# Routed layer over Strassen products: bias on the copy of P1, GpSimd additions of x, two places more for x

## Chip, cores, metric

One core of one Trainium2 chip runs the whole program. The metric is device time in microseconds (us) of one execution, and the median over executions is compared.

## What is computed

```python
h = einsum('bct,bcd->bdt', x, cond_w[subject]) + cond_b[subject]   # (32*64) x 1024 values, as 2048 rows
dots = softmax(h @ centroids.T / 0.1)                              # 64 clusters
hits = dots > 0.01
query_sel = any(hits, axis=1)                                      # one bit per row
row_sel = any(hits, axis=0)[assignments]                           # one bit per output column
dense = h @ weight.T + bias                                        # 2048 x 1024 x 1024
out = x + where(query_sel[:, None] & row_sel[None, :], dense, 0)   # float32 throughout
```

## The kernel before, in words

The 2048 rows are 16 tiles of 128 rows. A first phase makes h tile by tile: TensorE mixes a tile (`mix`, L944), VectorE adds the conditional bias (`add_cond_bias`, L674), ScalarE rounds it to `y_hi` (`upper`, L521), and VectorE or GpSimd subtracts to `y_lo` (`lower`, L410), since each product is three passes (hi x hi, hi x lo, lo x hi). Two tiles are scored against the centroids at a time (`score(n)`, L963, `turn_scores(n)`, L974; then `centre` and `find_hits` on VectorE). The weight matrix is split likewise (`round_w` on ScalarE L553, `split_w` L415), and differences of its blocks, T1 to T4, are made by VectorE.

The dense product works on pairs of tiles. Pairs 3 and 4 (PLAIN) are multiplied plainly during the first phase; their eight blocks D11 to D22 are biased and kept ("parked", `park`, L727) in the places of h. The other six pairs, in the order 6, 7, 0, 1, 2, 5, go through seven Strassen (Winograd) products each, P1 to P7, of 12 matmuls of 512 columns (`product`, L1032). GpSimd makes the sums S1 to S4 of the left side (L443, L448, L454, L459) and lowers each left operand (`lower_left`, L436) once ScalarE has rounded it (`upper_left`, L615). The products use six PSUM banks in turn, and four cells hold left operands, so an operand is rounded when the product four places earlier is done.

VectorE puts the four output blocks together from the banks. Four of its steps matter here. `keep_e1` (ScalarE, L541) copies P1 to SBUF. `sum_c11` adds the bias to the bank of P2 (L757) and then P1 (L760); `take_ev` (L769), `take_x` (L778) and `take_eu` (L783) form running sums, and `finish_c22`, `finish_c21` and `finish_c12` add them to the banks of P7, P4 and P3, where C21 takes the bias a second way (L797) and `right_of_p5` (L773) serves C22 and C12. `finish` then masks a block (L745) and adds it to x, which has been loaded again to the block's home (L749). The masks come from `query_bits` and `row_bits`. A parked block takes `finish_parked`: mask (L734), then

```python
dve.wait_ge(x_parked_loaded, 16 * PLAIN_FINISHED.index((b, s)) + 16)
dve.wait_ge(masked, ADDED_AT[b, s])
dve.tensor_tensor(at, at, x_parked[:, :], ALU.add).then_inc(added, 1)
```

There is one place for x of parked blocks (`x_parked`) and one for C11 (`late[:, 3, :]`, printed as mix_w), so each load waits for the addition or store before it. SyncE issues loads and stores in one hand-written order. The lists TAKEN and FINISHED say at what count of a semaphore a step of VectorE is done; all engines run in the order in which the code is written. In the steady part, three periods of seven products, VectorE takes in pair s and C11 of the next pair t:

```python
for s, t in ((0, 1), (1, 2), (2, 5)):
    right_of_p5(s)
    finish_parked(*PARKED_LATE[s][0])
    take_ev(s)
    ...
```

Pair 5 comes last; its last product P3 is made in two halves (L1032, then L935 and L938 for each half, and two stores, L401).

## Time and profile before

| what | us |
|---|---|
| median of 3 runs (lowest, highest) | 234.31 (234.03, 234.54) |
| profiled execution, its own time | 235.95 |
| its span in the profile | 234.2 |
| mean granted TensorE clock in it | 0.988 of full speed |

The span is what the hardware profiler recorded, first to last instruction; the execution's time has 1.75 us around it. The profile is one execution, whose own time is 1.64 us above the median, while its span is 0.1 us below that median. In a timeline "x2" merges equal instructions in a row, and the bracket at its end tells how long the engine was idle and who released it. PE is TensorE, DVE VectorE, ACT ScalarE, POOL GpSimd and SP SyncE.

### The profile page before, as it was taken

The numbers are of one execution on the slowest core, as the hardware profiler recorded it, in microseconds if no ns is written. First come the engines' busy times: TensorE is split into PE (matmuls) and PEld (weight loads), VectorE is DVE, ScalarE is ACT, GpSimd is POOL, SyncE is SP. The second block draws the span as 40 slices with busy tenths as digits, with TensorE's granted clock in tenths as the row PEclk, the third lists the DMA queues.
The fourth block names the chain that finished last, engine by engine and source line by source line (L and its number), as shares of the span: only waits on it lengthen the run. The fifth ranks groups of instructions, "written<-read, shape, count | busy, mean of one in ns | idle before, by whom it ended". The sixth has DMA issues, their size and how long they took to land.

```text
span 234.2 us, 3209 instructions
## 1 busy us (share of the span) xinstructions
PE 218.6 (93%) x1164; PEld 187.2 (80%) x1164; DVE 184.3 (79%) x242; ACT 68.6 (29%) x106; POOL 109.8 (47%) x78
## 2 busy tenths in 40 slices
PE   7799999999999999997999996999999999999960
PEld 6689989898888888976778884888888888888850
DVE  7166999996558461477868699999999999999995
ACT  2146563840021000447337221223222222322000
POOL 1444444400000000025894999957959968975000
PEclk9999999999999999999999999999999999999995
DMA  4668999950000000010001305383265456435352
GB/s 141 234 207 294 316 348 382 384 173 0 0 0 3 0 0 0 4 45 0 0 3 45 110 24 179 140 270 141 99 216 173 134 186 217 137 134 179 138 178 90
DMA packets 17184, 31.17 MB, mean 133 GB/s; under 512 B 4176, under 2 KB 4432, under 8 KB 17168
## 3 DMA queue, kind: packets, MB, share of 16 engines
q1 hardware_dynamic: 16560, 29.90, 37.5%
q10 hardware_dynamic: 608, 1.07, 1.5%
q8 instruction: 9, 0.15, 0.3%
q14 instruction: 7, 0.06, 0.1%
HBM read 22.57 MB, written 8.39 MB: 132 GB/s over the span
## 4 chain that ended last, share of the span: by engine, by line
DVE 34%; PE 27%; issue 12%; SPq 9%; POOL 9%; ACT 4%; DMA 4%; DVEq 0%; POOLq 0%; ACTq 0%
PE bank L1017 19%; DVE bank L745 7%; PE bank L944 5%; SPq L277 5%; DVE y_all L734 4%; POOL y_lo L436 4%; DMA mix_w<-cond_w_dram 3%; PE ps_score_t L963 2%; DVE y_all L749 2%; ACT t_hi L553 2%; POOL y_all L454 2%; SPq L273 2%; DVE t_lo L415 2%; SPq L265 2%; DVE bank L797 2%
## 5 line engine op out<-in xcount | busy, mean ns | idle before, releaser
L436 POOL TENSOR_TENSOR y_lo<-y_all,y_hi 128x512 fp32r<-128x512 f32 x32 | 45.4, 1421 | 18.1 <-ACT y_hi L615 18.1
L1032 PE MATMUL bank<-t_hi,y_hi 128*128 128x512 f32 x96 | 37.5, 391 | 2.1 <-issue 2.1
L1032 PE MATMUL bank<-t_lo,y_hi 128*128 128x512 f32 x96 | 37.4, 389 | 0.0
L1032 PE MATMUL bank<-t_hi,y_lo 128*128 128x512 f32 x96 | 37.3, 389 | 0.0
L944 PE MATMUL bank<-mix_w,y_all 128*128 128x128 f32 x256 | 34.6, 293 | 2.3 <-issue 1.9
L944 PEld LDWEIGHTS bank<-mix_w,y_all 128*128 128x128 f32 x256 | 32.6, 206 | 4.1 <-issue 3.1
L615 ACT ACTIVATE y_hi<-y_all 128x512 fp32r<-128x512 f32 x32 | 20.1, 630 | 50.6 <-PE bank L1032 46.7
L443 POOL TENSOR_TENSOR s_keep<-y_all 128x512 f32<-128x512 f32 x6 | 8.7, 1458 | 54.8 <-DVE y_lo L410 54.8
L521 ACT ACTIVATE y_hi<-y_all 128x1024 fp32r<-128x1024 f32 x16 | 16.7, 1057 | 40.6 <-PE bank L1017 23.7
L674 DVE TENSOR_TENSOR y_all<-bank,cond_bias 128x512 f32<-128x512 f32 x32 | 20.5, 682 | 9.7 <-PE bank L944 8.6
L1032 PE MATMUL bank<-B_hi,y_hi 128*128 128x512 f32 (+1 forms) x72 | 27.8, 386 | 0.0
L1032 PE MATMUL bank<-B_lo,y_hi 128*128 128x512 f32 (+1 forms) x72 | 27.6, 384 | 0.0
L1032 PE MATMUL bank<-B_hi,y_lo 128*128 128x512 f32 (+1 forms) x72 | 27.6, 384 | 0.0
L1032 PEld LDWEIGHTS bank<-t_hi,y_hi 128*128 128x128 f32 x96 | 18.0, 188 | 6.6 <-issue 2.9
L1032 PEld LDWEIGHTS bank<-t_hi,y_lo 128*128 128x128 f32 x96 | 18.0, 188 | 3.7
L1032 PEld LDWEIGHTS bank<-t_lo,y_hi 128*128 128x128 f32 x96 | 18.0, 188 | 3.7
L410 POOL TENSOR_TENSOR y_lo<-y_all,y_hi 128x1024 fp32r<-128x1024 f32 x5 | 12.0, 2393 | 19.2 <-ACT y_hi L521 19.2
L1017 PE MATMUL bank<-B_hi,y_hi 128*128 128x512 f32 x48 | 18.7, 390 | 0.0
L1017 PE MATMUL bank<-B_lo,y_hi 128*128 128x512 f32 x48 | 18.7, 390 | 0.0
L1017 PE MATMUL bank<-B_hi,y_lo 128*128 128x512 f32 x48 | 18.7, 389 | 0.0
L745 DVE SCALAR_TENSOR_TENSOR bank<-bank,query_bits,cond_bias 128x512 int32<-128x512 int32 x23 | 17.5, 759 | 0.8
L727 DVE TENSOR_TENSOR y_all<-bank,cond_bias 128x512 f32<-128x512 f32 x8 | 5.5, 688 | 15.6 <-PE bank L1017 15.6
(99 smaller groups left out, 409.4 us busy)
## 6 DMA issues: line engine op xcount, KB each, us to landing
y_all<-x_dram SPq DMA_DIRECT2D x15, 512.0 KB, 6.7
out_dram<-y_all SPq DMA_DIRECT2D x25, 256.0 KB, 2.1
y_all<-x_dram SPq DMA_DIRECT2D x20, 256.0 KB, 3.1
b_raw<-ffn_w_dram SPq DMA_DIRECT2D x4, 1024.0 KB, 7.8
x_parked<-x_dram SPq DMA_DIRECT2D x8, 256.0 KB, 3.0
mix_w<-x_dram SPq DMA_DIRECT2D x6, 256.0 KB, 2.9
out_dram<-mix_w SPq DMA_DIRECT2D x6, 256.0 KB, 2.0
mix_w<-cond_w_dram SPq DMA_DIRECT2D x32, 16.0 KB, 4.3
```

The lines of the kernel that those rows point to most:

```text
L277: sp.dma_start(mix_w[h * C:(h + 1) * C, i, h * D:(h + 1) * D], cond_w[bass.ds(subject, 1), :, :].rearrange("a c d -> (a c) d")).then_inc(m ...
L410: eng.tensor_tensor(y_lo[i // 2 % 2][:, k, :, :], y_all[:, i, :, :], y_hi[i // 2 % 2][:, k, :, :].bitcast(F32), ALU.subtract).then_inc(sig ...
L436: pool.tensor_tensor(lo, left_source(product), hi.bitcast(F32), ALU.subtract).then_inc(left_lo, 1)
L443: pool.tensor_tensor(s1_keep[:, :, :], y_half(2 * s + 1, 0), y_half(2 * s + 1, 1), ALU.add).then_inc(s_made["S1"], 1)
L521: act.activation(y_hi[i // 2 % 2][:, i % 2, :, :], y_all[:, i, :, :], ACT.Copy).then_inc(y_hi_ready, 1)
L615: act.activation(left_parts(product)[0], left_source(product), ACT.Copy).then_inc(left_hi, 1)
L674: add = dve.tensor_tensor(y_half(i, h), bank[:, :].rearrange("p (c r) -> p c r", r=P), cond_bias[:, i * P:(i + 1) * P].unsqueeze(1).to_bro ...
L734: dve.scalar_tensor_tensor(out=bits(at), in0=bits(at), scalar=query_bits[:, i:i + 1], in1=row_bits[:, columns], op0=ALU.bitwise_and, op1=A ...
L745: dve.scalar_tensor_tensor(out=bits(at), in0=bits(at), scalar=query_bits[:, i:i + 1], in1=row_bits[:, columns], op0=ALU.bitwise_and, op1=A ...
L944: mm = pe.matmul(mix_banks[i % 2][c // HC][:, (c % HC) * P:(c % HC + 1) * P], x_tile(i)[:, c * P:(c + 1) * P], mix_w[:, i, :], start=True, ...
L1017: mm = pe.matmul(plain_bank(b, s)[:, :], a[:, c, :], w, start=(c == 0 and m == 0), stop=(c == FC - 1 and m == 2))
L1032: mm = pe.matmul(bank[:, columns], a[:, c, :], b[:, c, columns], start=(c == 0 and m == 0), stop=(c == HC - 1 and m == 2))
```

## The change

What it does, by parts:

1. `keep_e1` on ScalarE is gone. VectorE's new `take_e1(s)` adds the bias to P1 while copying it, so every block built on it has the first half of the bias; L757 and L797 go. C12 and C22 need the second half in its place, so the difference of the halves is written once over the second half (`bias_diff`, after the last `park`), and `take_w5` adds that.
2. `finish_parked` becomes `mask_parked` on VectorE and `add_parked` on GpSimd. The masks stand elsewhere in VectorE's order.
3. In the last pair the additions of x to C22 and C21 and the addition of `rest` (the part of C12 without P3) go to GpSimd. VectorE's masks for them write to free places (`more[:, 1, :]`, `x_parked`).
4. `cent_parts` now lies over the place that four early tensors share, and a new tensor `more` gives two places for x: C11 and the parked blocks each alternate between two. The first use of the new ones waits for the last score. SyncE's order follows.
5. `lower` of tiles 12 and 14 goes from VectorE to GpSimd, ahead of its S1 of pair 6.
6. The four bias rows are spread over four banks early, and ScalarE copies them before it rounds the centroids; `lower(1)` stands one step earlier.

```diff
@@ DVE: P1, P2, parked
-                dve.tensor_tensor(bank, bank, ffn_bias[:, 0:BANK], ALU.add).then_inc(taken, 1)
-                dve.wait_ge(taken, TAKEN_AT["B2", s])
-                dve.wait_ge(e1_kept, KEPT_AT[s])
+            def take_e1(s):
+                n = PAIR_ORDER.index(s)
+                if n >= 3:
+
+                    dve.wait_ge(taken, TAKEN_AT["C12", PAIR_ORDER[n - 3]])
+                dve.tensor_tensor(e1_of(s), product_of("P1", s), ffn_bias[:, 0:BANK], ALU.add).then_inc(taken, 1)
...
-                                         op0=ALU.bitwise_and, op1=ALU.bitwise_and).then_inc(masked, 1)
-                dve.wait_ge(x_parked_loaded, 16 * PLAIN_FINISHED.index((b, s)) + 16)
-                dve.wait_ge(masked, ADDED_AT[b, s])
-                dve.tensor_tensor(at, at, x_parked[:, :], ALU.add).then_inc(added, 1)
+                                         op0=ALU.bitwise_and, op1=ALU.bitwise_and).then_inc(parked_masked, 1)
...
-                dve.tensor_tensor(bank, bank, ffn_bias[:, 0:BANK], ALU.add).then_inc(taken, 1)
                 finish(bank, "C21", s)
...
-            lower(dve, 12, y_lo_even)
+            dve.wait_ge(parked_ready, 4 * len(PLAIN))
+            dve.tensor_tensor(ffn_bias[:, BANK:2 * BANK], ffn_bias[:, BANK:2 * BANK], ffn_bias[:, 0:BANK],
+                              ALU.subtract).then_inc(bias_diff, 1)
             lower(dve, 13, y_lo_odd)
             add_cond_bias(14)
-            lower(dve, 14, y_lo_even)
@@ POOL
+            pool.wait_ge(y_lo_even, 6)
+            lower(pool, 12, y_lo_even)
+            lower(pool, 14, y_lo_even)
...
+            def add_parked(b, s):
+                turn = PLAIN_FINISHED.index((b, s))
+                pool.wait_ge(parked_masked, turn + 1)
+                pool.wait_ge(x_parked_loaded[turn % 2], 16 * (turn // 2 + 1))
+                pool.tensor_tensor(parked(b, s), parked(b, s), x_for_parked(b, s), ALU.add).then_inc(parked_added, 1)
...
+                if p == "P3" and s in PARKED_LATE:
+                    add_parked(*PARKED_LATE[s][0])
+                if p == "P5" and before in PARKED_LATE:
+                    add_parked(*PARKED_LATE[before][1])
...
+            pool.wait_ge(rest_ready, 1)
+            pool.wait_ge(again_loaded["C12"][1], 16 * (len(PAIR_ORDER) // 2))
+            pool.tensor_tensor(home("C12", 5), home("C12", 5), e1_of(5), ALU.add).then_inc(rest_ready, 1)
+            add_late("C22", 0, more[:, 1, :])
+            add_late("C21", 1, x_parked[:, :])
@@ SP, the end
-            store("C22", 5)
-            store("C21", 5)
+            for n, b in enumerate(("C22", "C21")):
+                rows, columns = rows_of(b, 5)
+                sp.wait_ge(late_added, n + 1)
+                sp.dma_start(out_rows[rows, columns], home(b, 5)).then_inc(stored[b], 16)
```

How the rows stand now, at three places. Line numbers are those of each kernel. First VectorE, from `take_x(6)` through the split of T4 (1024 elements wide) to C11 of pair 0. Before:

```order
L778 TENSOR_TENSOR mix_w<-bank,y_all 128x512
L773 TENSOR_TENSOR bank<-bank,cond_bias 128x512
L769 TENSOR_TENSOR y_all<-bank,mix_w 128x512
L778 TENSOR_TENSOR mix_w<-bank,y_all 128x512
L415 TENSOR_TENSOR t_lo<-b_raw,t_hi 128x1024
L734 SCALAR_TENSOR_TENSOR y_all<-y_all,query_bits,cond_bias 128x512
L738 TENSOR_TENSOR y_all<-y_all,x_parked 128x512
L415 TENSOR_TENSOR t_lo<-b_raw,t_hi 128x1024
L757 TENSOR_TENSOR bank<-bank,cond_bias 128x512
L760 TENSOR_TENSOR bank<-bank,mix_w 128x512
```

Now:

```order
L812 TENSOR_TENSOR mix_w<-bank,y_all 128x512
L807 TENSOR_TENSOR bank<-bank,cond_bias 128x512
L766 SCALAR_TENSOR_TENSOR y_all<-y_all,query_bits,cond_bias 128x512
L803 TENSOR_TENSOR y_all<-bank,mix_w 128x512
L812 TENSOR_TENSOR mix_w<-bank,y_all 128x512
L433 TENSOR_TENSOR t_lo<-b_raw,t_hi 128x1024
L789 TENSOR_TENSOR mix_w<-bank,cond_bias 128x512
L433 TENSOR_TENSOR t_lo<-b_raw,t_hi 128x1024
L766 SCALAR_TENSOR_TENSOR y_all<-y_all,query_bits,cond_bias 128x512
L794 TENSOR_TENSOR bank<-bank,mix_w 128x512
```

The mask of D11 (L766) stands ahead of the first half of T4 and its addition has left; the copy of P1 (L789) stands between the halves, and the mask of D12 behind them.

Second GpSimd in the same stretch, from S1 of pair 0 (L443, now L467) to the lowering of P3's left operand of pair 6. Before:

```order
L443 TENSOR_TENSOR s_keep<-y_all 128x512
L436 TENSOR_TENSOR y_lo<-y_all,y_hi 128x512
L448 TENSOR_TENSOR y_all<-y_all 128x512
L436 TENSOR_TENSOR y_lo<-y_all,y_hi 128x512
L454 TENSOR_TENSOR y_all<-y_all 128x512
L436 TENSOR_TENSOR y_lo<-y_all,y_hi 128x512
```

Now:

```order
L467 TENSOR_TENSOR s_keep<-y_all 128x512
L454 TENSOR_TENSOR y_lo<-y_all,y_hi 128x512
L460 TENSOR_TENSOR y_all<-y_all,x_parked 128x512
L472 TENSOR_TENSOR y_all<-y_all 128x512
L454 TENSOR_TENSOR y_lo<-y_all,y_hi 128x512
L460 TENSOR_TENSOR y_all<-y_all,more 128x512
L478 TENSOR_TENSOR y_all<-y_all 128x512
L454 TENSOR_TENSOR y_lo<-y_all,y_hi 128x512
```

Two additions of x (L460) stand among the lowerings, one ahead of that for P4 of pair 7 and one behind it.

Third the end on VectorE, in before from the mask of C22 of pair 5 to the two halves of C12. Before:

```order
L745 SCALAR_TENSOR_TENSOR bank<-bank,query_bits,cond_bias 128x512
L749 TENSOR_TENSOR y_all<-y_all,bank 128x512
L924 SCALAR_TENSOR_TENSOR mix_w<-mix_w,query_bits,cond_bias 128x512
L928 TENSOR_TENSOR y_all<-y_all,mix_w 128x512
L795 TENSOR_TENSOR bank<-bank,y_all 128x512
L797 TENSOR_TENSOR bank<-bank,cond_bias 128x512
L745 SCALAR_TENSOR_TENSOR bank<-bank,query_bits,cond_bias 128x512
L749 TENSOR_TENSOR y_all<-y_all,bank 128x512
L935 SCALAR_TENSOR_TENSOR bank<-bank,query_bits,cond_bias 128x256
L938 TENSOR_TENSOR y_all<-y_all,bank 128x256
L935 SCALAR_TENSOR_TENSOR ps_score<-ps_score,query_bits,cond_bias 128x256
L938 TENSOR_TENSOR y_all<-y_all,ps_score 128x256
```

Now, from the sum of C22 on (L962), and in the second list what GpSimd does last:

```order
L962 TENSOR_TENSOR bank<-bank,mix_w 128x512
L965 SCALAR_TENSOR_TENSOR mix_w<-mix_w,query_bits,cond_bias 128x512
L968 SCALAR_TENSOR_TENSOR more<-bank,query_bits,cond_bias 128x512
L972 TENSOR_TENSOR bank<-bank,y_all 128x512
L974 SCALAR_TENSOR_TENSOR x_parked<-bank,query_bits,cond_bias 128x512
L980 SCALAR_TENSOR_TENSOR bank<-bank,query_bits,cond_bias 128x256
L984 TENSOR_TENSOR y_all<-y_all,bank 128x256
L980 SCALAR_TENSOR_TENSOR ps_score<-ps_score,query_bits,cond_bias 128x256
L984 TENSOR_TENSOR y_all<-y_all,ps_score 128x256
```

```order
L551 TENSOR_TENSOR y_all<-y_all,mix_w 128x512
L547 TENSOR_TENSOR y_all<-y_all,more 128x512
L547 TENSOR_TENSOR y_all<-y_all,x_parked 128x512
```

Three additions have left VectorE for GpSimd (L551 and L547), and one bias addition (L797) is gone.

## Rows read from the trace of the kernel before

**Rows 1.** Page of before, part 1: busy time, share of the span, instructions
```profile
PE 218.6 (93%) x1164; PEld 187.2 (80%) x1164; DVE 184.3 (79%) x242; ACT 68.6 (29%) x106; POOL 109.8 (47%) x78
```
**Rows 2.** Who waited for whom, TensorE: us in total, times, longest
```profile
PE bank L1032 <- issue: 2.1, 1, 2.1
PE ps_score L974 <- ACT scores_t L527: 1.2, 1, 1.2
PE bank L944 <- DMA mix_w<-cond_w_dram: 0.5, 1, 0.5
```
**Rows 3.** Timeline of TensorE: start us, us, instruction, [idle before <- releaser]
```profile
143.96 0.47 PE L1032 MATMUL bank<-t_hi,y_hi 128*128 128x512 f32 x1 [2.12 <-issue]
149.50 0.39 PE L1032 MATMUL bank<-B_hi,y_hi 128*128 128x512 f32 x1
222.94 0.28 PE L1032 MATMUL bank<-B_hi,y_hi 128*128 128x256 f32 x1
225.69 0.28 PE L1032 MATMUL ps_score<-B_hi,y_lo 128*128 128x256 f32 x1
```
**Rows 4.** Timeline of VectorE, last stretch
```profile
220.50 0.69 DVE L773 TENSOR_TENSOR bank<-bank,cond_bias 128x512 f32<-128x512 f32 x1
231.24 0.42 DVE L938 TENSOR_TENSOR y_all<-y_all,ps_score 128x256 f32<-128x256 f32 x1
```
**Rows 5.** VectorE groups, 143.8 to 220 us: busy us, mean ns of one
```profile
L738 DVE TENSOR_TENSOR y_all<-y_all,x_parked 128x512 f32<-128x512 f32 x7 | 10.3, 1466 | 0.7
L734 DVE SCALAR_TENSOR_TENSOR y_all<-y_all,query_bits,cond_bias 128x512 int32<-128x512 int32 x7 | 8.7, 1245 | 0.0
L797 DVE TENSOR_TENSOR bank<-bank,cond_bias 128x512 f32<-128x512 f32 x5 | 3.5, 699 | 0.2
```
**Rows 6.** Timeline of VectorE and GpSimd, 135.8 to 146 us
```profile
138.17 1.78 DVE L734 SCALAR_TENSOR_TENSOR y_all<-y_all,query_bits,cond_bias 128x512 int32<-128x512 int32 x1
140.05 1.60 DVE L738 TENSOR_TENSOR y_all<-y_all,x_parked 128x512 f32<-128x512 f32 x1
141.57 2.29 DVE L415 TENSOR_TENSOR t_lo<-b_raw,t_hi 128x1024 fp32r<-128x1024 f32 x1
137.12 2.28 POOL L436 TENSOR_TENSOR y_lo<-y_all,y_hi 128x512 fp32r<-128x512 f32 x1
144.97 1.29 POOL L436 TENSOR_TENSOR y_lo<-y_all,y_hi 128x512 fp32r<-128x512 f32 x1
```
**Rows 7.** Busy time by window: the last of the three periods
```profile
186.54:205.58 19.04, 19.04 (x86) 15.77 (x85) 18.13 (x23) 4.91 (x8) 15.54 (x13) 1.00 0.51 166
```
**Rows 8.** Timeline of VectorE, ScalarE and GpSimd, 96 to 127 us
```profile
97.86 2.36 DVE L410 TENSOR_TENSOR y_lo<-y_all,y_hi 128x1024 fp32r<-128x1024 f32 x2 [0.46 <-ACT y_hi L521]
102.55 1.23 DVE L410 TENSOR_TENSOR y_lo<-y_all,y_hi 128x1024 fp32r<-128x1024 f32 x1 [1.13 <-ACT y_hi L521]
130.39 0.69 DVE L749 TENSOR_TENSOR mix_w<-mix_w,bank 128x512 f32<-128x512 f32 x1 [2.21 <-DMA mix_w<-x_dram]
105.01 1.06 ACT L521 ACTIVATE y_hi<-y_all 128x1024 fp32r<-128x1024 f32 x1 [2.49 <-DVE y_all L674]
121.61 0.58 ACT L541 ACTIVATE mix_w<-bank 128x512 f32<-128x512 f32 x1
107.88 1.73 POOL L436 TENSOR_TENSOR y_lo<-s_keep,y_hi 128x512 fp32r<-128x512 f32 x1 [6.21 <-ACT y_hi L615]
126.58 3.33 POOL L436 TENSOR_TENSOR y_lo<-y_all,y_hi 128x512 fp32r<-128x512 f32 x2 [3.02 <-ACT y_hi L615]
```
**Rows 9.** Page of before, part 5: lowering of whole tiles on GpSimd, busy and mean
```profile
L410 POOL TENSOR_TENSOR y_lo<-y_all,y_hi 128x1024 fp32r<-128x1024 f32 x5 | 12.0, 2393 | 19.2 <-ACT y_hi L521 19.2
```
**Rows 10.** SyncE: loads of x (L304), two in a row, the last two stores
```profile
DMA to landing us min/median/max: 2.5/3.1/5.9
142.62 0.84 SPq L304 DMA_DIRECT2D y_all<-x_dram  x2
230.83 1.19 SPq L401 DMA_DIRECT2D out_dram<-y_all  x2
```

189 lines of the change are left out of this document (103 added, 86 removed).

## Prediction

> **What bounds the kernel now.** The page's busy times come first: TensorE is busy 93% of the span, VectorE 79%, GpSimd 47% [rows 1]. A share says nothing of a stage, so the second view is TensorE's list of waits, and it is short: 2.1 us at one product, 1.2 us at turning the scores of pair 6, 0.5 us for a load early on [rows 2]. The third is TensorE's timeline. After the wait of 2.12 us that ends at 143.96, where P4 of pair 6 waits for the low half of T4, nothing is missing: P3 of pair 6 starts at 149.50, P3 of pair 5 at 222.94, which is 27 products at 2.72 us, and the last matmul ends at 225.69 + 0.28 = 225.97 [rows 3]. So up to 226 the end is set by TensorE, that is by when P3 of pair 6 may start.
>
> From there on VectorE sets it. It takes P5 of pair 5 at 220.50, though TensorE had finished that product at 222.94 - 3 x 2.72 = 214.8: a lag of 5.7 us. Its last addition ends at 231.66 [rows 4], the span at 234.2, so store and ending take 2.5 us. There are thus two places for a gain: the start of P3 of pair 6, and the 5.7 us from TensorE's end to VectorE's.
>
> **The lag of VectorE.** In the busy stretch each parked block costs a mask of 1.25 us and an addition of 1.47 us on the mean, and each C21 a bias addition of 0.70 [rows 5]. The change takes two additions and one bias addition out of a period: 2 x 1.47 + 0.70 = 3.6 us. The copy of P1 with the bias takes the place of the bias addition on P2, both one instruction with a bank for input, so it costs nothing.
>
> The durations hold a second fact. VectorE's mask takes 1.78, its addition 1.60 and a 1024-wide split 2.29 where GpSimd works at the same time, and GpSimd's subtraction of 512 takes 2.28 beside them and 1.29 where it is free [rows 6]. The ends interlock: VectorE's 138.17 + 1.78 is 139.95, about 0.55 after GpSimd's 137.12 + 2.28 = 139.40. An instruction whose inputs both lie in SBUF waits for the other engine's whole instruction; those that read a bank don't. The Trainium skill, SBUF — State Buffer, section Who interferes with whom, calls this an exclusive lock on a shared port, taken by whoever starts first; the trace agrees.
>
> VectorE keeps two masks per period; should each wait a whole 1.29 for GpSimd, that is up to 1 us more. The period of 19.04 us holds 18.13 busy on VectorE and the next instruction starts without a gap [rows 7]; it would be at 15 to 16 us of work. The lag is gone long before pair 5.
>
> **GpSimd in the periods.** It has 11 instructions in a period (two more in the count lie over the window's edges) and is busy 15.54 us [rows 7], 1.41 each. With two additions it has 13. At 1.41 that is 18.3 us, at 1.29 with two waits of 0.6 for masks 18.0, under 19.04. Operands are rounded four products ahead, so a lateness of some us is absorbed. Cost 0; the cover is 0.7 to 1 us per period.
>
> **The start of P3 of pair 6.** This is where I expect the change to give something back. Four steps.
>
> (a) Before, VectorE lowers tiles 12 and 13 by 97.86 + 2.36 = 100.22 [rows 8], as TensorE comes to score them. Now GpSimd lowers tile 12; a whole tile takes it 2.39 us [rows 9], from 97.8, when ScalarE has rounded it, to 100.2, and VectorE's tile 13 waits behind it until 101.3. Scoring starts 1.1 us late. The wait of 1.2 for turning the scores [rows 2] pays for it: ScalarE copied them only after rounding tile 15, at 105.01 + 1.06, since VectorE lowered tile 14 (with its wait 2.4 us, [rows 8]) between the additions for 14 and 15. That lowering has left. P2 of pair 6 starts within 0.3 of before. On VectorE the two halves of T1 now meet a busy GpSimd, so the last hits come about 0.9 late, and P2 of pair 7, which waits for them, too.
>
> (b) Tile 14 was rounded by 102.55 [rows 8] and is now 1.1 later, so GpSimd lowers it from 103.6 to 106.0, then makes S1 of pair 6, which waits for VectorE's tile 15, until 108.4; ScalarE rounds (0.6), and its first left operand starts at 109.1 in place of 107.88 [rows 8]: 1.2 late. The sums and operands behind it follow. ScalarE, without its copy of P1 (0.58 long, 0.5 net), wins 0.5, so GpSimd's pair of operands of 126.58 [rows 8] starts 0.7 late.
>
> (c) From there to the operand of P3 of pair 6, which ended at 144.97 + 1.29 = 146.26 [rows 6], GpSimd has two additions more, 2 x 1.29 = 2.6, and is no longer held by VectorE's addition, about 0.5. It ends at 146.26 + 0.7 + 2.6 - 0.5 = 149.1.
>
> (d) TensorE would come to P3 of pair 6 at 149.50 - 2.12 + 0.9 = 148.3 by its own line, as T4 is out of the way: VectorE's mask and addition ahead of the second half (1.78 + 1.60, [rows 6]) have left, a copy of 0.7 has come in, and the half that ended at 143.86 ends near 142, before P4 wants it at 142.7. The later of 148.3 and 149.1 counts. P3 of pair 6 starts at 149.1, **0.4 us earlier**, and TensorE ends at 225.6.
>
> Bounds of this term: with no delay from scores and GpSimd, -2.1; with two more waits of 1.1 each behind splits of T3 and T4, the like of which rows 6 shows, +1.8. I take -0.4, as rows 6 has each of the waits in it once.
>
> **The end.** P7 of pair 5 is ready at 222.94 - 2.72 - 0.4 + 0.15 = 220.0. `take_eu` (0.7) frees the place of x for C12, at 220.7. SyncE issues that load, which lands after 2.5 to 3.1 us [rows 10]; I take 2.9, 223.6. GpSimd is idle and waiting; its three additions at 1.29 end at 227.5. VectorE's masks for them (five instructions of 0.7 to 0.85 from 220.7, 224.8) come in time, and C12's second half on VectorE, 0.49 + 0.42 after 225.6, ends at 226.6. So C21 on GpSimd is last, and SyncE, in order, issues C21 at 227.5 and the two halves of C12 after it, at 0.42 each, as two loads in a row take 0.84 [rows 10]. The last is issued at 228.4, where before it was issued behind 231.66. With the same 2.5 behind it the span ends at 230.9. Bounds: the load at 2.5 (-0.4); the load at 4.5, between median and longest landing of 5.9, and stores that crowd (+2).
>
> **At nothing:** the second place for C11. VectorE's wait of 2.21 at 130.39 for that load [rows 8] goes, but VectorE then waits for S4 from GpSimd, now 0.7 later. The early bias rows and `lower(1)` are covered by the loads, for which TensorE waits 0.5 at tile 8 whatever came before [rows 2]. The more loads in flight: places alternate, each load has half a period.
>
> **Sum:** 230.9 against the span of 234.2 is -3.3, of which 0.4 lie at P3 of pair 6 and 2.9 at the end. The execution profiled took 235.95 with 1.75 around its span; the median of the runs is 234.31. I take the difference from that: **231.0 us**.
>
> **Rivals.** A measurement of this kernel can tell some 0.2% (0.5 us) from no change.
>
> 1. GpSimd is less of a limit than in (b) and (c): hits and operands come on time, the 2.12 goes whole. For it: GpSimd has waits for ScalarE of 3.02 and 6.21 in front of two rows of rows 8. Against: from 126.58 on it had none. 234.31 - 2.1 - 2.9 - 0.3 = 229.0. Chance 10%.
> 2. The front gives more back than it gets: tile 13 behind tile 12, hits late by 2 and GpSimd at the upper bound. P3 of pair 6 at +1.8 in place of -0.4: 231.0 + 2.2 = 233.2. Chance 9%.
> 3. Moving between these two engines frees nothing. The Trainium skill, Perfetto Trace Analysis, section Optimizing Scalar/DVE Operations, warns that offloading between VectorE and GpSimd might not help as they share a read port. As a mechanism of this kernel: each mask, split and SBUF addition waits for a GpSimd that is now never idle, and VectorE's lag stays. It needs 3.6 us of waits in a period from two masks, where one wait is at most 1.3. Time 233.9 to 234.5. Chance 4%.
> 4. Slower: GpSimd becomes the bound of the periods. From 19.04 / 13 = 1.47 us per instruction on, TensorE waits for left operands. At 1.60, halfway from 1.29 to what it takes beside VectorE, a period is 20.8, three of them 5.2 longer: 231.0 + 5.2 = 236.2. Against: the mean was 1.41 with four instructions of VectorE in its way, and now two. Chance 4%.
>
> **Numbers.** The forecast, 229.9 to 232.2 by its own bounds, has 73%. The four rivals have 27%. The range 229.4 to 232.9 leaves out rival 1's and 2's outer halves and 3 and 4. Faster by over 0.2%: the forecast and rivals 1 and 2, 92%; within 0.2%: rival 3, 4%; slower: rival 4, 4%.
>
> **What would show it.** In the new profile: TensorE's 2.1 us at P4 of pair 6 is gone and a wait of some 0.5 to 1 for GpSimd's `y_lo` stands at P3 of pair 6 in its place; VectorE has idle time in front of `take_w5` in each period, and takes P5 of pair 5 within 0.3 us of its end; GpSimd is busy 95% from 127 to 155 and has 17 to 18.5 us of 19 in a period; score of pair 6 starts near 101.3; GpSimd's last addition ends near 227.5, 1 us after VectorE's. Wrong it is if TensorE waits for `y_lo` in the later periods, if VectorE still takes P5 of pair 5 late, or if the last store is issued by then behind VectorE's halves and not behind GpSimd.

## The result, and the profile after

| what | before | changed |
|---|---|---|
| median of 20 runs each, same chip (lowest, highest), us | 235.41 (233.89, 238.79) | 233.16 (231.83, 235.66) |
| ratio, 95% interval | | 0.9917 (0.9894, 0.994) |
| profiled execution, its own time | 235.95 | 232.98 |
| its span | 234.2 | 231.2 |
| mean granted TensorE clock in it | 0.988 | 0.983 |

The change makes the kernel 0.83% faster, 1.95 us. The forecast was 3.3 us (234.31 to 231.0), and its range of 229.4 to 232.9 ends 0.26 us under the value measured. Medians here are over all executions and ratios over those within 1.5% of the fastest of their kernel, so a ratio and the quotient of two medians need not agree. Two more measurements of the same changed kernel further down give ratios of 0.9936 and 0.9944, so the gain is some 1.3 to 2 us, 40 to 60% of what was forecast. Before's own median lay at 235.2 to 235.7 each time, 0.9 to 1.4 us over the three runs that the forecast started from.

The two profiled executions differ by 2.97 us in their own times, the medians by 2.25. Before's profiled execution lay 0.54 us above its median and the changed kernel's 0.18 below, and that they flatter the change is a part of the story.

Page of after, part 1 (for [rows 1]), and the busy time in the same stretch as [rows 7]; the columns are the engines PE, PEld, DVE, ACT, POOL, then granted clock, DMA share and GB/s:

```profile
PE 218.1 (94%) x1164; PEld 187.0 (81%) x1164; DVE 168.8 (73%) x224; ACT 65.5 (28%) x100; POOL 125.3 (54%) x91
...
186.54:205.58 19.04, 19.04 (x86) 15.77 (x85) 13.44 (x20) 4.43 (x7) 17.29 (x14) 1.00 0.45 151
```

In a period VectorE is busy 13.4 us where it was 18.1, GpSimd 17.3 where it was 15.5, and TensorE has no gap. So the rival by which GpSimd bounds the periods did not come, nor the one by which VectorE gets nothing.

Who waited for whom on TensorE, in us in total, times, longest (for [rows 2]):

```profile
PE ps_score_t L1009 <- issue: 1.9, 2, 1.3
PE bank L990 <- issue: 1.4, 1, 1.4
PE ps_score_t L1138 <- DVE hits L718: 1.2, 1, 1.2
...
PE ps_score L1020 <- ACT scores_t L573: 1.1, 1, 1.1
PE bank L990 <- DMA mix_w<-cond_w_dram: 0.6, 1, 0.6
PE bank L1074 <- POOL y_lo L454: 0.5, 1, 0.5
```

The 2.1 us ahead of P4 of pair 6 are gone. In their place stand 1.3 us at the score of pair 6 (the longest "issue"), 1.2 for the last hits (0.2 before), 0.5 for GpSimd's `y_lo` at P3 of pair 6, and 1.1 for ScalarE's copy of the scores. That last line looks like the one in [rows 2] and isn't it: it lies at 36.99 us, at the turn of pair 2's scores, where before had no wait. The timelines show all five in order of time:

```profile
36.99 0.66 PE L1020 MATMUL ps_score<-fold,scores_t 128*128 128x64 f32 x4 [1.08 <-ACT scores_t L573]
...
102.21 0.36 PE L1009 MATMUL ps_score_t<-y_hi,cent_parts 128*128 128x256 f32 x1 [1.30 <-issue]
...
117.38 0.38 PE L1138 MATMUL ps_score_t<-ones_col,hits 128*64 128x1 bf16 x7 [1.20 <-DVE hits L718]
...
149.39 0.47 PE L1074 MATMUL bank<-B_hi,y_hi 128*128 128x512 f32 x1 [0.46 <-POOL y_lo L454]
...
225.69 0.28 PE L1074 MATMUL ps_score<-B_hi,y_lo 128*128 128x256 f32 x1
```

P3 of pair 6 starts at 149.39, against 149.50 in [rows 3], and the last matmul ends at 225.97, to the hundredth as before. All of the 3.0 us between the two spans lies behind TensorE's end. That end, on VectorE, GpSimd and SyncE (for [rows 4]):

```profile
214.97 0.70 DVE L807 TENSOR_TENSOR bank<-bank,cond_bias 128x512 f32<-128x512 f32 x1 [0.44 <-PE bank L1074]
...
223.88 1.29 POOL L551 TENSOR_TENSOR y_all<-y_all,mix_w 128x512 f32<-128x512 f32 x1 [6.85 <-DMA y_all<-x_dram]
225.13 1.28 POOL L547 TENSOR_TENSOR y_all<-y_all,more 128x512 f32<-128x512 f32 x1
226.36 1.26 POOL L547 TENSOR_TENSOR y_all<-y_all,x_parked 128x512 f32<-128x512 f32 x1
226.60 0.42 DVE L984 TENSOR_TENSOR y_all<-y_all,ps_score 128x256 f32<-128x256 f32 x1
...
226.43 1.56 SPq L412 DMA_DIRECT2D out_dram<-y_all  x2
228.04 0.92 SPq L417 DMA_DIRECT2D out_dram<-y_all  x2
```

VectorE takes P5 of pair 5 at 214.97, as TensorE delivers it, where [rows 4] had 220.50. GpSimd has waited 6.85 us for the load of x, adds three times, and its last addition ends at 227.62, 0.6 us behind VectorE's last at 227.02. The store of C21 waits for it, and C12's two stand behind that one on SyncE. The span ends 5.2 us after TensorE's last matmul, where in before it was 8.2.

The stretch around T4 of pair 6 (for [rows 6]):

```profile
136.83 2.24 DVE L433 TENSOR_TENSOR t_lo<-b_raw,t_hi 128x1024 fp32r<-128x1024 f32 x1
138.99 0.68 DVE L789 TENSOR_TENSOR mix_w<-bank,cond_bias 128x512 f32<-128x512 f32 x1
139.59 1.71 DVE L433 TENSOR_TENSOR t_lo<-b_raw,t_hi 128x1024 fp32r<-128x1024 f32 x1
141.22 1.77 DVE L766 SCALAR_TENSOR_TENSOR y_all<-y_all,query_bits,cond_bias 128x512 int32<-128x512 int32 x1
...
137.94 2.27 POOL L454 TENSOR_TENSOR y_lo<-y_all,y_hi 128x512 fp32r<-128x512 f32 x1
140.18 2.27 POOL L460 TENSOR_TENSOR y_all<-y_all,x_parked 128x512 f32<-128x512 f32 x1
142.41 1.74 POOL L472 TENSOR_TENSOR y_all<-y_all 128x512 f32<-128x512 f32 x1
...
147.85 1.28 POOL L454 TENSOR_TENSOR y_lo<-y_all,y_hi 128x512 fp32r<-128x512 f32 x1
```

T4's second half ends at 141.30 instead of 143.86. The two engines take turns: each instruction whose inputs lie in SBUF ends 0.5 to 1.2 us behind the other engine's last, and the copy of P1 at 138.99, which reads a bank, takes its plain 0.68. By the Trainium skill, SBUF — State Buffer, section Who interferes with whom, the two engines share a port pair that one of them holds at a time. These rows agree, with 2.27 beside VectorE for a lowering of 512 that takes 1.28 at 147.85, where no instruction of VectorE with both inputs in SBUF runs beside it.

Of what was put at nothing, the second place for C11 did what it should: VectorE has no wait for a load at 130 us. In its place it waits for S4 from GpSimd, 2.43 us where before had 0.52, as the prediction said in kind. A wait for a load of x stands later. Both cost nothing at the end, since VectorE has time:

```profile
132.56 0.69 DVE L803 TENSOR_TENSOR y_all<-bank,mix_w 128x512 f32<-128x512 f32 x1 [2.43 <-POOL y_all L483]
...
154.66 0.69 DVE L778 TENSOR_TENSOR y_all<-y_all,bank 128x512 f32<-128x512 f32 x1 [2.23 <-DMA y_all<-x_dram]
```

### The profile page after: what moved, and what is told of

It reads as the page before. It is cut to its first block, busy times and chain, and to the rows that moved or that the text cites. A ratio compares the mean times of both kernels' runs of the same rounds, so it can differ in the third digit from the quotient of the medians.

```text
span 231.2 us, 3200 instructions
## 1 busy us (share of the span) xinstructions
PE 218.1 (94%) x1164; PEld 187.0 (81%) x1164; DVE 168.8 (73%) x224; ACT 65.5 (28%) x100; POOL 125.3 (54%) x91
## 4 chain that ended last, share of the span: by engine, by line
PE 62%; POOL 17%; DVE 7%; ACT 5%; issue 5%; DMA 1%; POOLq 1%; DVEq 0%; ACTq 0%
PE bank L1074 31%; PE bank L1059 19%; PE bank L990 7%; POOL y_lo L454 5%; DVE y_all L706 3%; PE ps_score_t L1009 3%; POOL s_keep L467 2%; POOL y_all L478 2%; POOL y_lo L428 2%; DVE y_lo L428 2%; POOL y_all L472 2%; PE ps_score L1085 2%; ACT y_hi L567 2%; ACT t_hi L591 2%; POOL y_all L460 2%
## 5 line engine op out<-in xcount | busy, mean ns | idle before, releaser
L428 POOL TENSOR_TENSOR y_lo<-y_all,y_hi 128x1024 fp32r<-128x1024 f32 x7 | 16.7, 2381 | 76.0 <-ACT y_hi L567 76.0
L990 PE MATMUL bank<-mix_w,y_all 128*128 128x128 f32 x256 | 34.1, 292 | 1.9 <-issue 1.4
L567 ACT ACTIVATE y_hi<-y_all 128x1024 fp32r<-128x1024 f32 x16 | 16.7, 1057 | 41.9 <-PE bank L1059 23.7
L1009 PE MATMUL ps_score_t<-y_hi,cent_parts 128*128 128x256 f32 x64 | 16.3, 292 | 2.1 <-issue 1.9
L428 DVE TENSOR_TENSOR y_lo<-y_all,y_hi 128x1024 fp32r<-128x1024 f32 x9 | 14.5, 1621 | 4.5 <-ACT y_hi L567 4.5
```

The source lines that it names most:

```text
L428: eng.tensor_tensor(y_lo[i // 2 % 2][:, k, :, :], y_all[:, i, :, :], y_hi[i // 2 % 2][:, k, :, :].bitcast(F32), ALU.subtract).then_inc(sig ...
L567: act.activation(y_hi[i // 2 % 2][:, i % 2, :, :], y_all[:, i, :, :], ACT.Copy).then_inc(y_hi_ready, 1)
L990: mm = pe.matmul(mix_banks[i % 2][c // HC][:, (c % HC) * P:(c % HC + 1) * P], x_tile(i)[:, c * P:(c + 1) * P], mix_w[:, i, :], start=True, ...
L1009: mm = pe.matmul(ps_score_t[:, 0:2 * P].rearrange("p (k r) -> p k r", r=P), cent_parts[:, c, :, :].rearrange("p a k -> p (a k)"), y[:, :, ...
```

## Experiments

The kernels were measured in four groups. The four kernels of a group share a chip and the runs of before. Before's medians in the groups were 235.47, 235.35, 235.24 and 235.68.

### The two kernels again

Before, unedited:

> The kernel before, unchanged, against itself. Theory A (the profiled execution of before, 235.95 with a span of 234.2, was a long one of its kind, and the sum of the prediction is 0.7 us too large because it was made against it): the spans of these executions scatter around 233.5, and few reach 234.2. Theory B (the execution was typical, and the change really saves less than its two traces show side by side): the spans lie around 234.2. Ratio 1.000 within 0.3% by both.

Ratio 0.9994 (0.9971 to 1.0018). The spans of the twelve executions have their middle at 233.65 us and three of them reach 234.2, so theory A holds: the execution that the sum was made against was a long one, by some 0.5 us. The changed kernel, unedited, in the second and the fourth group:

> The changed kernel once more, to see how its executions differ. Theory A (in the changed kernel TensorE sets the end, so a stretch of half clock in the busy part shows in the time in full, where before it was hidden by VectorE's lag of 5.7 us; a stretch early on, while loads set the pace, costs nothing): if the profiled execution has a stretch of half clock of 3.4 us behind 100 us, TensorE's last matmul ends about 1.7 us later than in the first trace of the change (225.97) and the span is 1.7 us longer (232.9); with none there, 231.2. Rival (the front differs between executions, by when loads land): the start of the scores of pair 6 differs by more than 0.5 us between the two traces of the changed kernel, and the time with it, whatever the clock.

> The changed kernel again, unedited, to compare with on the same chip. Expected from its two earlier medians (233.16 and 234.44, before 235.4): ratio 0.991 to 0.994. Last matmul ends between 225.9 and 228.5 in the profile, by the number of half-clock stretches.

234.44, 0.9936 (0.9903 to 0.9969), and 233.95, 0.9944 (0.9907 to 0.998). What these give beside the ratios is more executions to look at, and they are not alike. TensorE's clock falls to half, 1.2 GHz, for stretches of 3.4 or 6.8 us, in one execution here, in another there:

| execution | at half clock ahead of the last matmul, us | score of pair 6 | last matmul ends | span | behind it |
|---|---|---|---|---|---|
| before, first | none | 100.32 | 225.97 | 234.2 | 8.2 |
| before, second | 7.8-11.2, 144.3-147.7 | 100.02 | 227.29 | 233.6 | 6.3 |
| changed, first | 8.4-15.2 | 102.21 | 225.97 | 231.2 | 5.2 |
| changed, second | 7.8-14.6, 38.5-41.9, 120.4-123.8 | 103.86 | 228.49 | 233.8 | 5.3 |
| changed, third | 8.8-15.7, 36.1-39.6, 121.5-124.9 | 104.34 | 229.02 | 234.2 | 5.2 |

In the first two rows TensorE's lateness does not reach the end of before: its last matmul is 1.3 us later and its span 0.6 shorter, as VectorE is behind anyway. In the changed kernel the span follows TensorE's end at 5.2 to 5.3 each time. Its second execution ends 2.5 us later on TensorE than the first; 1.65 of that is there at the score of pair 6 and 0.87 comes behind it, so theory A and the rival on the front each hold in part. The execution that the forecast was made on has no such stretch, and 8.2 behind the last matmul where the other has 6.3.

Half clock alone doesn't order the times, though. Of the changed kernel's twenty executions in the result, nine had a mean granted clock of 0.981 to 0.984 and took 232.93 to 233.36 us, five had 0.998 or 0.999 and took 234.20 to 234.53, and two had 0.969 and took 235.46 and 235.66. No execution of the kind with 0.998 has a profile, so why those with the most clock are 1 us slower than the nine is open.

### Does each kernel hide a late TensorE?

Six more matmuls ahead of P5 of pair 1, in before and in the changed kernel, into a bank that is written again:

```diff
             for p, s in PRODUCTS[4:-1]:
+                if (p, s) == ("P5", 1):
+                    operands_ready(p, s)
+                    pe.wait_ge(masks_ready, 3)
+                    for _ in range(6):
+                        pe.matmul(ps_score[:, :], left_parts((p, s))[0][:, 0, :], w_hi[RIGHT[p]][:, 0, :], start=True, stop=True)
                 whole_product(p, s)
```

> The kernel before with six matmuls of 512 columns more on TensorE, into a bank that is free, ahead of P5 of pair 1 (near 173 us): 6 x 0.2275 = 1.37 us of delay put in on purpose; their result is overwritten. Theory A (before, VectorE's lag of 5.7 us hides what TensorE loses, so lateness of TensorE, from the clock or the front, costs nothing up to some 3 us): TensorE ends 1.4 us later, the span is the same, ratio 0.998 to 1.002. Rival (lateness of TensorE counts in both kernels alike): 1.4 us slower, ratio 1.006.

> The changed kernel with the same six matmuls at the same place. Theory A (in the changed kernel TensorE sets the end): 1.4 us slower than the change, whatever the rest of the execution does; time from the start of the scores of pair 6 to TensorE's end 125.2 where it was 123.8 in the two traces without half clock there. Rival (GpSimd or VectorE sets the pace in the periods): less than 0.7 us.

> The changed kernel with six more 512-column matmuls ahead of P5 of pair 1 (into a bank that is written again; nothing else changes). At full clock they are 6 x 0.227 = 1.36 us. Theory (in the changed kernel nothing hides TensorE's lateness): median 1.2 to 1.6 us over that of r_after2, last matmul to span's end stays 5.2 to 5.3. Rival (VectorE or GpSimd still hide it, as before's lag did, where the same six cost 0.9993 of the time): under 0.4 us over r_after2, and last matmul to span's end shorter by a microsecond.

Before: 234.48, ratio 0.9993 (0.9957 to 1.0029). 1.36 us would be 0.6%, outside the interval: hidden. The changed kernel in the third group gave six executions, five from 236.51 to 237.01 and one of 232.83, too far apart for a ratio. In the fourth: 235.99, 0.9981 (0.9944 to 1.0018), beside 0.9944 (0.9907 to 0.998) and 233.95 without the six, which is +0.9 us by the ratios, whose intervals overlap, and +2.0 by the medians.

Executions of like mean clock tell it better. With the six matmuls four of the five at 0.980 or 0.981 took 234.56 to 234.65 us (the fifth 237.05), and the three of the changed kernel at 0.983 or 0.984 in the same group 233.04 to 233.44: 1.1 to 1.6 us apart. In before there is no such shift: with the six, seven at 0.980 or 0.981 took 233.47 to 234.38 and 236.52 to 236.94, and without them six at 0.979 to 0.981 took 234.40 to 234.74 and 236.33 to 236.57.

The profile of the changed kernel with the six pairs well with that of the result, as this execution too has the clock at half in 8.5 to 15.4 alone. TensorE's and SyncE's ends:

```profile
102.38 0.36 PE L1009 MATMUL ps_score_t<-y_hi,cent_parts 128*128 128x256 f32 x1 [1.30 <-issue]
...
227.24 0.28 PE L1074 MATMUL ps_score<-B_hi,y_lo 128*128 128x256 f32 x1
...
229.73 0.91 SPq L417 DMA_DIRECT2D out_dram<-y_all  x2
```

The score is 0.17 later than in after's profile, the last matmul 1.55 and the last store 1.69: all of the 1.36 us reaches the end. One thing speaks against a simple picture. Of before's two executions with a stretch at 144 us, the one with the six matmuls ends 1.5 us later (span 235.1 against 233.6, both 6.3 behind the last matmul), so before has nothing left to hide with once such stretches have used it up. VectorE's timeline there agrees: it waits for TensorE at P2 of the next pair, in that one of before's three executions alone,

```profile
187.92 0.70 DVE L757 TENSOR_TENSOR bank<-bank,cond_bias 128x512 f32<-128x512 f32 x1 [1.02 <-PE bank L1032]
```

and again for 0.57 us a period later. What the median shows is then the executions that had room.

### Undoing the early bias rows (part 6)

First `lower(1)` put back behind the addition for tile 2; then the four bias rows one behind each tile on TensorE and their copies between ScalarE's roundings too; then also the two banks in turn, so that `score(0)` no longer waits for the fourth copy, which undoes all of part 6:

```diff
             add_cond_bias(1)
-            lower(dve, 1, y_lo_odd)
             add_cond_bias(2)
+            lower(dve, 1, y_lo_odd)
@@ second, PE
-            spread_bias(0)
...
             mix(0, range(HC))
+            spread_bias(0)
...
             mix_next(1)
+            spread_bias(1)
@@ third, PE
-            pe.wait_ge(bias_kept, 4)
             score(0)
```

> The changed kernel with one swap undone: lower(1) again after the conditional bias of tile 2 on VectorE. Theory A (the swap makes tile 2 late, so that GpSimd's lowering of tile 2 meets VectorE's of tile 3, and this delay of some 0.6 us runs on to the wait of 1.1 us at TensorE for the scores at 37 us): that wait falls to 0.4 or less, park of D22 of pair 4 moves from 97.4 to about 96.8, and the time is 0.4 to 0.9 us (0.2 to 0.4%) below that of the change. Rival (the delay comes from the early bias rows or from when the loads land): no difference, within 0.2 us.

> The changed kernel with the whole of part 6 undone: the bias rows one by one behind the tiles as before, on TensorE and ScalarE, and lower(1) as before. Theory A (only the swap of lower(1) costs): the same as that swap alone, within 0.2 us. Rival (the bias rows at the very start, which leave TensorE with fewer columns between 5 and 9 us, are what makes the granted clock fall to half for some 7 us there): no stretch of half clock at 8 to 15 us in any execution, mean granted clock 0.998 in every one, and 0.3 to 0.6 us faster than the swap alone.

> The changed kernel with the whole of part 6 undone: the bias rows use two banks in turn as before, one behind each tile, lower(1) where it was, and score(0) no longer waits for all four bias copies (earlier run e_front kept that wait and the four banks). Theory (the early part is not free): score of pair 6 starts at 100.0 to 100.6 in place of 102.2 to 103.9, half-clock time at the start is at most 3.4 us in place of 6.8, and the median is 0.5 to 1.2 us under that of the changed kernel on the same chip, ratio to before 0.986 to 0.990. Rival (the lateness at the start has nothing to do with part 6, each execution has its own): start of the score within the spread of the changed kernel, ratio 0.990 to 0.994 like it.

233.01, 0.9881 (0.9857 to 0.9905); 232.81, 0.9904 (0.9874 to 0.9934); 232.11, **0.9864 (0.983 to 0.9898)**. The third stands beside 0.9944 for the changed kernel on the same chip: part 6 costs 0.8%, some 1.8 us by the medians (the two intervals are apart, but only just: 0.9898 and 0.9907). Beside the 0.9917 of the result it is 0.5%, 1.2 us, and there the intervals overlap by a hair (0.9898 and 0.9894). Single steps of it can't be ranked by the ratios, as the intervals of the first two overlap; the trace of the first says more, below. The expectation of the second calls it the whole of part 6, but it keeps the four banks and the wait ahead of `score(0)`; its rival, by which no stretch of half clock would be left at the start, did not come (7.7 to 11.1 in its profile). The start of both, first the changed kernel, in windows of 6 to 12 and 12 to 16 us (columns as above) and in the timelines:

```profile
6.00:12.00 6.00, 5.01 (x20) 3.67 (x21) 1.49 (x4) 1.59 (x4) 2.84 (x1) 0.70 0.72 234
12.00:16.00 4.00, 4.00 (x23) 4.00 (x23) 1.66 (x3) 1.82 (x3) 2.10 (x1) 0.60 0.77 258
...
19.21 0.36 PE L1009 MATMUL ps_score_t<-y_hi,cent_parts 128*128 128x256 f32 x1 [0.25 <-DVE y_lo L428]
...
22.59 2.29 DVE L428 TENSOR_TENSOR y_lo<-y_all,y_hi 128x1024 fp32r<-128x1024 f32 x1 [1.12 <-ACT y_hi L567]
...
21.43 2.36 POOL L428 TENSOR_TENSOR y_lo<-y_all,y_hi 128x1024 fp32r<-128x1024 f32 x1 [5.18 <-ACT y_hi L567]
...
36.57 0.36 ACT L573 ACTIVATE scores_t<-ps_score_t 128x256 f32<-128x256 f32 x1
```

and with all of part 6 undone:

```profile
6.00:12.00 6.00, 4.99 (x26) 4.46 (x27) 1.63 (x4) 1.12 (x2) 2.85 (x1) 0.72 0.67 232
12.00:16.00 4.00, 4.00 (x29) 3.27 (x29) 2.71 (x5) 2.84 (x4) 2.37 (x1) 1.00 0.76 254
...
21.33 1.23 DVE L428 TENSOR_TENSOR y_lo<-y_all,y_hi 128x1024 fp32r<-128x1024 f32 x1 [1.12 <-ACT y_hi L567]
...
34.28 0.36 ACT L573 ACTIVATE scores_t<-ps_score_t 128x256 f32<-128x256 f32 x1
...
100.10 0.36 PE L1009 MATMUL ps_score_t<-y_hi,cent_parts 128*128 128x256 f32 x1 [1.30 <-issue]
...
224.48 0.28 PE L1076 MATMUL ps_score<-B_hi,y_lo 128*128 128x256 f32 x1
```

Two things are to be seen. The clock: in both the first window has it at about 0.7, but with the early bias rows it stays at half until 15.2, with TensorE mixing all the while, and else it is back from 11.5. Of the ten profiles of kernels with early bias rows in this study, eight have the 6.8 us and two none; of the eight of kernels without them, none has 6.8, five have 3.4 and three none. And the order on VectorE: tile 3 is lowered while GpSimd lowers tile 2 and takes 2.29 us instead of 1.23; VectorE is then 2.3 us behind, ScalarE's copy of pair 2's scores comes 2.3 us later (36.57 against 34.28), and TensorE waits 1.08 for it. Score of pair 6 starts 2.1 us sooner without part 6, and the last matmul ends at 224.76, 1.2 sooner. In between this execution has a stretch at half clock (117.3 to 120.7) that the changed kernel's has not.

The first of the three kernels shows the order by itself, in an execution with the same stretch of 8.4 to 15.2:

```profile
22.03 1.22 DVE L428 TENSOR_TENSOR y_lo<-y_all,y_hi 128x1024 fp32r<-128x1024 f32 x1 [1.13 <-ACT y_hi L567]
...
36.04 0.66 PE L1020 MATMUL ps_score<-fold,scores_t 128*128 128x64 f32 x4 [0.39 <-ACT scores_t L573]
...
101.25 0.36 PE L1009 MATMUL ps_score_t<-y_hi,cent_parts 128*128 128x256 f32 x1 [1.30 <-issue]
```

With `lower(1)` put back, tile 3's lowering takes 1.22 again, the wait for the scores is 0.39, as theory A had it, and score of pair 6 starts 0.96 sooner. So about half of what part 6 costs at that place is this one swap. For the stretch at the start there is a pair too, if a less clean one: the kernel without the late additions (below) has the same front as the changed one and an execution without the stretch, and its score starts at 100.75 instead of 102.21. Starts of this score spread within a kernel, however, by 2.1 us over three executions of the changed one, and the first kernel under Together, with the bias rows behind the tiles, has it at 102.31. So 2.1 us is what two traces show and not the cost of part 6; that is the ratio's 0.5 to 0.8%.

### The lowerings of tiles 12 and 14 back on VectorE (part 5)

```diff
@@ POOL
-            pool.wait_ge(y_lo_even, 6)
-            lower(pool, 12, y_lo_even)
-            lower(pool, 14, y_lo_even)
@@ DVE
+            lower(dve, 12, y_lo_even)
...
+            lower(dve, 14, y_lo_even)
```

> The changed kernel with part 5 undone: lower of tiles 12 and 14 back on VectorE. Theory A (step (a) and (b) of the prediction: GpSimd's lowering of tile 12 makes scoring of pair 6 1.1 us late, the hits 1 us late and GpSimd's chain 1.2 us late): scoring of pair 6 starts with the end of the mixes (101.0), the wait of 1.2 us for the hits shrinks to 0.4, the wait for scores at TensorE returns with 1.2, P3 of pair 6 starts 0.7 to 1.0 us earlier, and the time is 0.6 to 1.0 us below the change. Rival (the move pays, as VectorE has splits to make there): 0.5 us slower than the change.

233.05, 0.9911 (0.9878 to 0.9944). On TensorE the waits trade places:

```profile
100.68 0.36 PE L1007 MATMUL ps_score_t<-y_hi,cent_parts 128*128 128x256 f32 x1 [0.26 <-issue]
106.74 0.66 PE L1018 MATMUL ps_score<-fold,scores_t 128*128 128x64 f32 x4 [1.17 <-ACT scores_t L569]
...
117.57 0.67 PE L1136 MATMUL ps_score_t<-ones_col,hits 128*64 128x1 bf16 x16 [0.15 <-DVE hits L714]
```

1.04 less at the score, 1.05 less at the hits, 0.2 less at the score of pair 7, and 1.17 more at the turn, which is 1.1 us less in the profile. The ratio doesn't show it beside 0.9917 for the change.

### The late additions (part 3), and their order

First GpSimd's last three additions removed, with VectorE doing them as in before. Second, C22 ahead of `rest` on GpSimd, since its inputs are there while the load for C12 is still on its way:

```diff
@@ POOL, first kernel
-            pool.tensor_tensor(home("C12", 5), home("C12", 5), e1_of(5), ALU.add).then_inc(rest_ready, 1)
-            add_late("C22", 0, more[:, 1, :])
-            add_late("C21", 1, x_parked[:, :])
@@ DVE, first kernel
+            dve.tensor_tensor(home("C22", 5), home("C22", 5), bank, ALU.add).then_inc(late_added, 1)
...
+            dve.tensor_tensor(last, last, rest, ALU.add).then_inc(rest_ready, 1)
...
+            dve.tensor_tensor(home("C21", 5), home("C21", 5), bank, ALU.add).then_inc(late_added, 1)
@@ POOL, second kernel
+            add_late("C22", 0, more[:, 1, :])
             pool.wait_ge(rest_ready, 1)
...
-            add_late("C22", 0, more[:, 1, :])
             add_late("C21", 1, x_parked[:, :])
```

> The changed kernel with part 3 undone: in the last pair VectorE adds x to C22, rest to C12 and x to C21 itself, in the banks, and GpSimd does nothing there. Theory A (once VectorE has no lag, it needs no help at the end; GpSimd's three additions wait for the load of C12 and end 1 us after VectorE's last): the last addition ends 1.5 to 2 us after TensorE's last matmul, the span 0.3 us shorter to 0.2 longer than the change, ratio against it 0.999 to 1.001. Rival (part 3 carries a part of the gain, as three instructions of 0.69 leave the engine that ends last): 1.0 to 2.0 us slower than the change.

> The changed kernel with GpSimd's last three additions and VectorE's masks for them in another order: C22 first, while the load for C12 is under way, then rest, then C21. Theory A (the end is the chain of take_eu of pair 5, the load of x for C12, three additions on GpSimd, three stores in order): the last addition on GpSimd ends 1.1 to 1.3 us earlier, within 0.3 of VectorE's last one, and the span is 0.7 to 1.1 us shorter than the change. Rival (what ends last is VectorE's second half of C12 and its store): no change, within 0.2 us.

233.37, 0.9924 (0.9896 to 0.9952): as good as the changed kernel, whose ratio in this group was 0.9936. The span ends 5.2 us behind the last matmul in both. VectorE without its lag can do these additions itself; its last one ends at 227.3, 2.7 us behind TensorE's 224.57, where 1.5 to 2 was expected. The new order: 233.93, 0.9891 (0.9856 to 0.9926), an interval that overlaps the changed kernel's, and 4.6 us behind the last matmul, 0.6 less:

```profile
225.24 1.73 POOL L547 TENSOR_TENSOR y_all<-y_all,more 128x512 f32<-128x512 f32 x1 [5.74 <-DVE more L966]
226.93 1.29 POOL L552 TENSOR_TENSOR y_all<-y_all,mix_w 128x512 f32<-128x512 f32 x1
228.18 1.27 POOL L547 TENSOR_TENSOR y_all<-y_all,x_parked 128x512 f32<-128x512 f32 x1
```

TensorE's last matmul ended at 228.43 there. GpSimd's first addition comes 3.2 us ahead of that instead of 2.1.

### The additions to parked blocks back on VectorE (part 2)

`add_parked` on VectorE right behind the mask, the two places for x kept.

```diff
@@ POOL
-            add_parked("D11", 3)
...
-            add_parked("D12", 3)
...
-                    add_parked(*PARKED_LATE[s][0])
...
@@ DVE, mask_parked
+                turn = PLAIN_FINISHED.index((b, s))
+                dve.wait_ge(x_parked_loaded[turn % 2], 16 * (turn // 2 + 1))
+                dve.wait_ge(parked_masked, turn + 1)
+                dve.tensor_tensor(at, at, x_for_parked(b, s), ALU.add).then_inc(parked_added, 1)
```

> The changed kernel with the additions of x to parked blocks back on VectorE, right behind each mask (the masks stay where the change puts them). Theory A (the prediction's steps (b) to (d): GpSimd's two additions among its lowerings make P3 of pair 6 wait; VectorE without the bias addition and without the lag would carry its own additions): no wait for GpSimd's y_lo at P3 of pair 6, TensorE ends 0.5 us earlier than the change, VectorE is busy 18 of 19 us in a period but takes P5 of pair 5 within 2 us of its end; time 0 to 0.6 us below the change. Rival (the additions on GpSimd are what takes VectorE's lag away): the lag is back at 3 us or more, 2 us slower than the change.

233.56, 0.9903 (0.9865 to 0.994), the same as with them on GpSimd (0.9936, 0.9903 to 0.9969). The wait of 0.46 at P3 of pair 6 is gone and the last matmul ends at 225.73; behind it stand 5.7 us. The period of [rows 7], and VectorE at P5 of pair 5:

```profile
186.54:205.58 19.04, 19.04 (x86) 15.77 (x85) 18.17 (x24) 4.43 (x7) 15.78 (x11) 1.00 0.46 151
...
215.41 0.69 DVE L799 TENSOR_TENSOR bank<-bank,cond_bias 128x512 f32<-128x512 f32 x1
```

VectorE has no wait in that period, as in before (18.17 us busy; the rest lies between instructions), because it is still catching up, and it takes that product at 215.41, 0.7 us behind its end. It comes to the P5 of the four last pairs at 163.25, 180.21, 197.78 and 215.41, so a round of its own work takes 17.0 to 17.6 us where in before it took 18.1 to 19.0, and against TensorE's 19.04 that is enough. The rival, by which the additions on GpSimd are what takes the lag away, did not come.

### Together

First the bias rows behind each tile (four banks, as in the second kernel on part 6) with the new order. Then also the additions to D11 and D12 of pair 3 behind the lowerings for P6 of pair 0 and P2 of pair 1, with SyncE's stores and loads for them later too, and tiles 12 and 14 on VectorE. Then the same with all of part 6 undone.

```diff
@@ POOL, second and third kernel
-            add_parked("D11", 3)
...
+                if (p, s) == ("P6", 0):
+                    add_parked("D11", 3)
+                if (p, s) == ("P2", 1):
+                    add_parked("D12", 3)
```

> The changed kernel with part 6 undone (the front as before) and the last additions of GpSimd reordered (C22, rest, C21). Theory A (the two effects are apart and add up): scores of pair 6 start by 100.8, TensorE's end to the end of the span 4.6 us instead of 5.2, time 1.3 to 2.0 us below the change, 232.0 or less in the median on the scale of 235.4 for before.

> As the one before, and in addition lower of tiles 12 and 14 back on VectorE, and GpSimd's additions for D11 and D12 of pair 3 later, behind its operands P6 of pair 0 and P2 of pair 1, with SyncE's stores and loads for them later too. Theory A (prediction's steps (a) to (c): GpSimd's lowering of tiles and its two early additions make P3 of pair 6 wait): the wait for hits at 116 us falls from 1.2 to 0.2, no wait for y_lo at P3 of pair 6, from the end of the mixes to TensorE's last matmul 1.0 to 1.6 us less than in the change; time 0.8 to 1.6 us below the kernel with the front and the order alone. Rival (moving the lowering back costs VectorE what it saves): no difference between the two.

> e_best3 with the two banks and without the wait ahead of score(0), so all of part 6 is undone there. Theory: the wait for the fourth bias copy ahead of score(0) costs some tenths that scores and mixes pass on, so 0 to 0.4 us under e_best3 (231.33, ratio 0.9823), ratio 0.980 to 0.983. Rival: e_front and e_best3 had all of it already, no difference: 0.982 to 0.985. A ratio of 0.988 or more would say that e_best3's single result was luck.

232.23, 0.9884 (0.9831 to 0.9936); 231.33, 0.9823 (0.9779 to 0.9867); 231.72, 0.9768 (0.9717 to 0.982), six executions each, those of the last from 229.02 to 234.90. The last two are not told apart: by medians 231.33 and 231.72 against 235.24 and 235.68 beside them, 1.7% under before, and twice what the change brings.

## Why the forecast missed

**Where the 2.16 us between 231.0 and 233.16 lie.** 1.10 are in the start value: the median of three runs was 234.31, that of twenty is 235.41. 0.72 are in the executions profiled, before's 0.54 above its median and the changed kernel's 0.18 below, while the sum took the whole difference of such spans off a median. 0.33 are in the sum itself, 3.3 against the 2.97 between the two profiled executions. From 235.41 the forecast would have been 232.1, and a range moved by the same 1.10 would have held 233.16. That the sum fits the two profiles so well is in part luck: the last matmul was forecast at 225.6, and it ended at 225.97 with part 6 and at 224.76 without, so the term of part 6 was too low and the rest ahead of it too high.

**The bound and the lag (right, but not by the parts that were priced).** VectorE takes P5 of pair 5 as it is delivered, and the end behind TensorE shrank from 8.2 to 5.2; the forecast had 8.2 to 5.3 (230.9 - 225.6). GpSimd's last addition was expected at 227.5 and ended at 227.62.

The price was wrong in its parts. 2.94 of the 3.6 us per period were the two additions that leave VectorE, and with both back on it the lag is 0.7 us, 5.7 us stand behind the last matmul and the ratio is the same. With the late additions back the 5.2 stand. Both at once were not put back, and which of the other parts (the bias addition of 0.70 per period, the second places for x, the new order) take the lag away was not taken apart.

**GpSimd in the periods (right).** 17.29 us of 19.04, with no wait of TensorE. VectorE came to 13.4 where 15 to 16 was expected. It was to have idle time in front of `take_w5` in each period; it has none for pairs 0 and 1 and 0.4 us for pairs 2 and 5.

**P3 of pair 6 (right in kind, 0.3 off in one execution).** Forecast 149.1 with a wait for GpSimd, measured 149.39 with one of 0.46. The two other executions of the changed kernel, with a stretch of half clock at 120 us, have no wait there. Step (a) had the scores 1.1 us late and the hits 0.9; the scores were 1.9 late and the hits 1.65 (117.38 against 115.73, with 1.0 more of waiting). The rest of (a) is the front, below. Rival 2 gave 233.2, where the median lies, by a delay of 1.8 at P3 of pair 6, which the profile doesn't have: the right number by another way.

**Part 6, put at nothing (wrong).** This is the step that failed. The early bias rows and `lower(1)` were put down as covered by the loads. Their cover, the wait of 0.5 at tile 8, is smaller than what they cost: 0.5 to 0.8%, 1.2 to 1.8 us, of which 0.96 us at the score of pair 6 is `lower(1)` in one pair of traces. With part 6 undone and all else kept the ratio is 0.9864, 3.2 us; the forecast's 231.0 to 234.31 is 0.9859, 3.3 us. So the gain that was forecast is that of the change without its sixth part, and with it 1.3 to 1.95 us are left.

**The one execution (wrong in kind).** The term of 2.9 at the end was read as lag of VectorE, which it is, but lag is also room: in before a late TensorE costs nothing until the lag is used up (8.2 to 6.3), and in the changed kernel it counts in full. The sum said nothing of lateness that the profile of before did not show, because it would not have shown in its time either. How much of what part 6 costs is this can't be separated: the front makes TensorE late, and the lost room would make it count. No run put the early bias rows into before, so that before would have hidden them is an inference from the six matmuls and not shown.

**The range (too narrow).** The bounds given for the two terms, up to 2.2 us above the -0.4 at P3 of pair 6 and up to 2 above the end, reach well beyond 232.9, and 233.16 lies within them. No term stood for the start value, though the front gave the profiled execution as 1.64 us above the median. The 0.2% that a measurement was said to tell are 0.23% with twenty executions and up to 0.5% in the groups. In rival 4 three periods of 20.8 are 5.3 us longer and not 5.2, which changes nothing.

**What stays open.** Why the clock halves for 6.8 us in kernels with early bias rows is not settled; the correlation is with their order on TensorE, and no run varied that alone. Nor is it settled why the executions with the least time at half clock aren't the shortest, in before or in the changed kernel.
